# Mixer: joining two directions on VectorE with two operations a step in place of four

## The edit

The four `scalar_tensor_tensor` operations of a step, one for each position, each with its own factor for 96 lines, become one `tensor_tensor` multiplication of the backward direction by a factor broadcast over the channels, in place, and one `tensor_tensor` addition, each over 4 x 128 elements per line. The multiplication waits for the factors; the addition waits for the multiplication and for ScalarE's scaled forward direction. A semaphore is added for the multiplication.

```diff
+        s_sb = sem("y_backward_scaled")
@@
                 def lines_out(at, k, n):
+                    p0 = k % 2 * HL + n * CH
+                    y = y_t[0:LINE, p0:p0 + CH, :, :]
+                    factor = rstd[0:LINE, n % 3, :, 1:2].to_broadcast([LINE, CH, C])
+                    dve.wait_ge(s_r, at(HCH, n + 1))
+                    nc.vector.tensor_tensor(y[:, :, :, 1], y[:, :, :, 1], factor, ALU.mult).then_inc(s_sb, 1)
+                    dve.wait_ge(s_sb, at(HCH, n + 1))
                     dve.wait_ge(s_sf, at(HCH, n + 1))
-                    for j in range(CH):
-                        y = y_t[0:LINE, k % 2 * HL + n * CH + j, :, :]
-                        ins = nc.vector.scalar_tensor_tensor(out=y[:, :, 0], in0=y[:, :, 1],
-                                                             scalar=rstd[0:LINE, n % 3, j, 1:2], in1=y[:, :, 0],
-                                                             op0=ALU.mult, op1=ALU.add)
-                    ins.then_inc(s_z, 1)
+                    nc.vector.tensor_tensor(y[:, :, :, 0], y[:, :, :, 0], y[:, :, :, 1], ALU.add).then_inc(s_z, 1)
```

## The computation

```python
def _mixer(x, W_in, b_in, dw_w, dw_b, gamma, beta, W_out, b_out):
    uv = x @ W_in.T + b_in
    u, v = jnp.split(uv, 2, axis=-1)
    u = silu(u)
    v = silu(depthwise_conv(v, dw_w, taps=7) + dw_b)
    y = u * v
    y = (y - mean(y)) * rsqrt(var(y) + EPS) * gamma + beta   # over the 128 channels
    return y @ W_out.T + b_out
# forward and backward pass of rows and of columns, each normalised by itself
return (m_lr + m_tb + m_rl + m_bt) * 0.25
```

## The kernel as it stood

| what | value |
|---|---|
| time, median of three runs | 4286.57 us |
| profiled execution, its own time | 4291.64 us |
| its span | 4289.7 us |
| busy over the span: PE, DVE, ACT, POOL | 76%, 80%, 61%, 63% |
| busy in 1500 to 2300 us (800 us): PE | 551.14 us |
| DVE | 748.22 us |
| ACT | 595.95 us |
| POOL | 549.66 us |
| granted TensorE clock there | 0.50 |
| joins (L976): operations, busy, mean | 1536, 555.6 us, 419 ns |

### One profiled run, no edit

How to read it: one execution, slowest core, us unless ns; L and a number is a source line. 1 busy time by engine, 2 the same in 40 slices (tenths; PEclk the granted TensorE clock), 3 DMA queues, 4 the chain that set the end, 5 groups by cost and what they waited for, 6 DMA issues and landing times. The chain is left out here.

```text
span 4289.7 us, 80398 instructions
## 1 busy us (share of the span) xinstructions
PE 3247.5 (76%) x22158; PEld 2132.5 (50%) x22158; DVE 3419.0 (80%) x8331; ACT 2624.4 (61%) x6579; POOL 2710.2 (63%) x3110
## 2 busy tenths in 40 slices
PE   8999988377676666667676648778777777777877
PEld 4666668366565555555565523333333333333333
DVE  5666531399999999999999948888888888888888
ACT  3555530477777777777777726665655565655665
POOL 1333320376666666767666648777777777777778
PEclk9999955555555555555555569999999899999999
DMA  4666440555555555555555232232323231323210
GB/s 182 202 200 209 142 122 9 124 145 144 142 144 144 141 143 141 144 142 147 141 150 143 81 147 100 67 112 66 111 68 111 66 111 59 111 66 111 67 38 34
DMA packets 708903, 506.97 MB, mean 118 GB/s; under 512 B 374118, under 2 KB 670503, under 8 KB 703272
## 3 DMA queue, kind: packets, MB, share of 16 engines
q1 hardware_dynamic: 708392, 501.11, 38.8%
HBM read 312.17 MB, written 188.77 MB: 117 GB/s over the span
## 5 line engine op out<-in xcount | busy, mean ns | idle before, releaser
L809 POOL TENSOR_TENSOR rstd<-var,mhalf 96x8 f32<-96x8 f32 x384 | 768.1, 2000 | 524.7 <-DVE var L968 425.8
L1467 ACT ACTIVATE part<-pair,gate 128x128 f32<-128x128 f32 x2304 | 655.1, 369 | 633.4 <-PE pair L1367 493.1
L845 PE MATMUL pair<-t_w,v_t 55*96 55x96 f32 x8192 | 825.1, 387 | 67.1 <-ACT sv L895 35.4
L845 PEld LDWEIGHTS pair<-t_w,v_t 55*96 55x96 f32 x8192 | 748.6, 268 | 139.4 <-issue 59.4
L854 PE MATMUL bank<-ident,y_t 96*128 96x96 f32 x1536 | 351.1, 383 | 495.8 <-DVE y_t L976 495.6
L1648 DVE SCALAR_TENSOR_TENSOR acc<-pair,gate,acc 128x128 f32<-128x128 f32 x1728 | 606.1, 351 | 61.6
L903 ACT ACTIVATE y_t<-y_t,rstd 96x128 f32<-96x128 f32 x1536 | 504.3, 403 | 233.8 <-POOL rstd L809 227.8
L956 DVE TENSOR_TENSOR y_t<-sv,y_t 96x768 f32<-96x768 f32 x512 | 489.6, 956 | 113.5 <-ACT sv L895 111.0
L976 DVE SCALAR_TENSOR_TENSOR y_t<-y_t,rstd 96x128 f32<-96x128 f32 x1536 | 555.6, 419 | 23.1 <-ACT y_t L903 23.1
L1519 POOL TENSOR_TENSOR part<-part 128x256 f32<-128x256 f32 x576 | 430.3, 747 | 204.9 <-ACT part L1467 192.2
L963 DVE BATCH_NORM_STATS2 stats<-y_t 96x6 f32<-96x256 f32 x1536 | 534.4, 405 | 12.3 <-issue 11.4
(11 more groups left out here) (247 smaller groups left out, 6522.4 us busy)
## 6 DMA issues: line engine op xcount, KB each, us to landing
v_s<-v_tokens SPq DMA_DIRECT2D x768, 96.0 KB
u_s<-u_tokens SPq DMA_DIRECT2D x384, 192.0 KB, 2.7
xc<-in_x SPq DMA_DIRECT2D x32, 1152.0 KB, 6.8
v_tokens<-o_v SPq DMA_DIRECT2D x192, 192.0 KB, 2.1
u_tokens<-o_u SPq DMA_DIRECT2D x192, 192.0 KB, 2.5
z_cols<-zt SPq DMA_DIRECT2D x192, 192.0 KB, 2.8
z_rows<-zt SPq DMA_DIRECT2D x192, 192.0 KB, 2.8
zc<-z_cols SPq DMA_DIRECT2D x8, 4608.0 KB, 14.6
```

What stands on the lines that cost most here:

```text
L809: nc.gpsimd.tensor_tensor(rstd[0:LINE, n % 3, :, :], var[0:LINE, n % 3, :, :], mhalf[0:LINE, 0:1].unsqueeze(2).to_broadcast([LINE, CH, 2]) ...
L845: mm = nc.tensor.matmul(out[:, :, c, :], v_t[VR * r:VR * r + VK, k % 2, o, :, c], t_w[VR * r:VR * r + VK, o * CB + c, :].rearrange("p (m d ...
L1467: last = nc.scalar.activation(part[:, s % PR, e, :], pair[1][:, s % 2, e * C:(e + 1) * C], ACT.Copy, scale=gate[:, p, s, 4 + e:5 + e])
```

## On the chip

New time over old: 1.0402, so slower.

The changed kernel takes 4458.07 us (median of four, 4455.92 to 4461.35) against 4286.07 before (median of four, 4283.69 to 4288.49): 172 us more, ratio 1.0402 with a 95% interval of 1.0384 to 1.042. The profiled execution spans 4454.1 us.

What follows compares the result with a forecast made beforehand. The prediction took VectorE to bound the mixer. A join longer by 0.30 us, 384 times, adds 115 us to 4286.6, less a little hidden in idle time: 4390 us, range 4310 to 4480; a copy ahead of products was left unsized.

Steps and rivals of the forecast that it cites:

- VectorE sets the pace in the mixer: Mixer, 1500 to 2300 us: VectorE is 94% busy, so a join's cost there is paid nearly in full, 384 times.
- An operation of 512 elements takes 0.69 us: New join on VectorE: multiplication, 0.04 for its semaphore, and addition make 1.42 us; the stride of two adds no penalty.
- The hold-up of VectorE, 0.36 us, stays: Join, just after GpSimd's power starts: the old delay of 0.36 us remains between or ahead of the two new operations.
- The join grows by 0.30 us a step, 115 us in all: Two new operations replacing the four old on VectorE: 1.78 us against 1.48, 0.30 x 384 = 115 us.
- What hides: A little of the 115 us disappears in VectorE's idle time before products that wait for ScalarE.
- The copy pushed in front of a product: Long new operations may let GpSimd's copy go ahead of a VectorE product, which would add more; no size given.

## Afterwards

### Why the prediction was right in its direction and too small in its size

The change made the kernel 172 us slower (4458.07 against 4286.07). The forecast was 104 us, and the measured time lies inside its range of 4310 to 4480. The main cause is that the new join is longer than the old one on VectorE, the engine that sets the pace, and that, ending later, it lets GpSimd's copy of `v` in front of VectorE's next product. The joins take 110.7 us more in all (555.6 to 666.3) and the products behind the copy 84.5 more (489.6 to 574.1); some 22 us of this are hidden, as VectorE sits idle for that much less.

- **VectorE sets the pace in the mixer, so the join's cost is paid nearly in full.** Right for this change: of the 195 us that joins and products grew by, the steps of the mixer paid 170. Once the copy was held back, it no longer held in steps with products: there 0.27 us less on the join gave nothing.
- **An operation of 512 elements takes 0.69 us, with 0.04 between the two, and the stride of two costs nothing.** Right: 0.68, a gap of 0.04, 0.69. The kernel reads and writes the data in two passes where it had one. In the last 24 steps of the mixer, where nothing holds VectorE up, the join went from 1.13 to 1.41 us. Of these 0.28 us, by start and end of the records, the dependence between the two operations makes 0.12 (the gap of 0.04, and 0.08 by which records overlap otherwise); the rest is what the second pass costs beyond the two instructions that it saves. With the multiplication over half the channels the operation went from 685 to 417 ns.
- **The hold-up of VectorE, 0.36 us, stays, put down to GpSimd's power.** It stayed, as 0.29 us at the addition in steps without products and 0.41 at the multiplication in those with. Where it comes from was read wrongly. When the copy behind power was made to wait for a semaphore, it disappeared while power stood in the same place at the same length: the multiplication went from 1.09 to 0.68 us beside a power of 2.30, and the addition from 0.98 to 0.69 beside one of 2.01. The kernel before had it too: the same wait there made it 57 us faster, with the four old operations at 1.13 us in place of 1.48 in steps with products. The trace of the kernel before could have told: in its last 24 steps, where no copy follows power, the four operations take 1.13 us beside the same power of 1.67.
- **The join grows by 0.30 us a step, 115 us in all.** Nearly right in the sum, 0.29 and 110.7 us, and partly by luck: it grew by 0.34 us where there are products (1.48 to 1.82) and by 0.22 where there are none (1.48 to 1.70), because the hold-up did not stay at 0.36 but became 0.41 and 0.29. What hides was taken as a little, 11 us, and was about 22.
- **The copy pushed in front of a product "would add more".** This is the step that failed, as it was named and given no size. It lengthened the products by 84.5 us, more than the whole miss of 68. In the kernel before, the second product started at 1425.45 and the copy at 1425.57, and the copy waited (1.29 us); after, the copy started at 1429.27, the product at 1429.48, and the product waited (1.36 in place of 0.95). A join 0.33 us longer was enough to turn an order that hung on 0.12 us. A 96x1 operation put on GpSimd ahead of the copy turned it back, and the kernel took 4379 us, 79 less.

The Trainium skill's page "SBUF — State Buffer", section "SBUF: two separate sides", states that of a VectorE operation with two SBUF inputs and a GpSimd operation that reads SBUF, whichever starts first has the shared port pair for its whole length, and the other blocks. Between copy and product the traces agree on who waits, in both orders (copy 1.29 us behind the product, product 1.36 behind the copy); the copy that went first took 0.76, though, and 0.60 alone. For power they do not agree: multiplication and addition both ran at 0.68 and 0.69 us inside one power of 2.01 us, so for it the measurement decides.

What stays open is why a GpSimd operation that stands ready behind power holds VectorE up, when it starts itself only after power has ended. Its size does not seem to matter: with a 96x1 operation there in place of the 119x512 copy, the multiplication still took 1.09 us. Nor is it shown what holds the steps with products at 4.53 us once the hold-ups are gone.

### What to carry to other kernels

Count passes over the data first: replacing four fused operations by two unfused ones of four times the size saves two instructions and adds a pass and a wait, here 1.33 us against 1.05 from the join's start to the next operation's, with nothing held up. Then look at who stands next in line: where two engines compete for the same access, write down both start times and their distance; an operation that grows by more than that distance turns the order, and the price is that of the neighbour, which should be in the sum. Before a hold-up is put down to one neighbour, look for steps in the same trace where another neighbour is missing: here the last 24 steps had no copy, and no hold-up either. Holding back the engine with time to spare by a semaphore, until the busy one has passed, was worth 57 us in the unchanged kernel and 169 us in the changed one.

### What the runs showed of the hardware that was not expected

- GpSimd's power of 96x8 elements (1.6 to 2.3 us) does not block VectorE's two-input operations while it runs. With a GpSimd operation ready behind it (a copy of 119x512 or a multiplication of 96x1), a VectorE operation that runs beside it is longer by 0.29 to 0.41 us; with that operation waiting for a semaphore, or with none behind power, it isn't.
- The other way it holds: the same power takes 1.63 us alone, 2.01 behind the start of a multiplication of 96x512, and 2.30 behind that of a product of 96x768.
- A GpSimd operation of 96x1 elements, 0.32 us, with no wait of its own, changed the time of the kernel by 79 us (4458 to 4379), as it decided which engine came first.
- Taking 20 us out of the steps without products (433.6 to 413.6) did not shorten the kernel (4288.76 to 4296.25 us), as VectorE waited 24 us longer for ScalarE in the steps with products.
